# Hi and lo blocks of the heads' probabilities in one buffer, one transposing transfer of 4096 columns, and new orders on every engine

**Profile.** The page is one execution under the profiler, slowest core; times in us unless marked ns, Lnnn a source line. Parts: engine busy times, 40 slices in busy tenths (PEclk is TensorE's granted clock), DMA queues, the critical chain, the costliest instruction groups (busy, mean ns, idle before and its releaser), DMA issues.

```text
span 1153.4 us, 38860 instructions
## 1 busy us (share of the span) xinstructions
PE 1067.4 (93%) x14872; PEld 881.4 (76%) x14872; DVE 1045.6 (91%) x2911; ACT 1057.2 (92%) x3145; POOL 950.6 (82%) x1734
## 2 busy tenths in 40 slices
PE   4589999999999999999999999999999999999864
PEld 3467888888888878788878878887888888888642
DVE  4469999999999999999999999999999999999861
ACT  3479999999999999999999999999999999999852
POOL 3778998998988889898989889888988899898421
PEclk9889999999999999999999999999999999999985
DMA  5369999999999999999999999999999999999861
GB/s 148 65 110 147 180 175 172 187 184 172 175 184 175 164 177 182 170 183 172 175 180 174 177 182 171 172 184 184 167 175 184 178 182 168 183 179 156 140 121 40
DMA packets 643515, 190.07 MB, mean 165 GB/s; under 512 B 607232, under 2 KB 643328, under 8 KB 643328
## 3 DMA queue, kind: packets, MB, share of 16 engines
q1 hardware_dynamic: 642560, 187.24, 93.6%
q10 hardware_dynamic: 768, 0.33, 0.1%
HBM read 19.73 MB, written 16.78 MB: 32 GB/s over the span
## 4 chain that ended last, share of the span: by engine, by line
ACT 32%; DVE 32%; DMA 16%; PE 11%; issue 3%; POOL 3%; SPq 1%; DVEq 0%; POOLq 0%
DMA x<-in_x 9%; DMA h_t<-h_rows 5%; DMA mix_t<-mix_rows 3%; PE ps L406 3%; PE ps L408 2%; PE ps L407 2%; DVE x L787 2%; DVE head_nmax L826 2%; ACT ps L1060 2%; DVE head_nmax L822 2%; DVE x L878 2%; ACT ps L1055 2%; ACT ps L1049 2%; ACT ps L1066 2%; ACT relu L971 1%
## 5 line engine op out<-in xcount | busy, mean ns | idle before, releaser
L406 PE MATMUL ps<-w_hi,h_t 128*128 128x256 f16 (+2 forms) x1280 | 328.3, 266 | 31.1 <-DMA h_t<-h_rows 21.5
L407 PE MATMUL ps<-w_lo,h_t 128*128 128x256 f16 (+2 forms) x1280 | 329.9, 265 | 0.0
L408 PE MATMUL ps<-w_hi,h_t 128*128 128x256 f16 (+2 forms) x1280 | 329.7, 265 | 0.0
L406 PEld LDWEIGHTS ps<-w_hi,h_t 128*128 128x128 f16 x1280 | 125.4, 98 | 59.3 <-DMA h_t<-h_rows 26.9
L408 PE MATMUL ps<-h_t,w_lo 128*128 128x256 f16 x512 | 139.6, 273 | 0.0
L407 PE MATMUL ps<-h_t,w_hi 128*128 128x256 f16 x512 | 139.6, 273 | 0.0
L406 PE MATMUL ps<-h_t,w_hi 128*128 128x256 f16 x512 | 139.6, 273 | 0.0
L408 PEld LDWEIGHTS ps<-w_hi,h_t 128*128 128x128 f16 x1280 | 125.8, 98 | 14.3
L407 PEld LDWEIGHTS ps<-w_lo,h_t 128*128 128x128 f16 x1280 | 126.5, 99 | 12.4
L406 PEld LDWEIGHTS ps<-v_hi,head_t_hi 128*128 128x128 f16 x1024 | 82.5, 96 | 13.5 <-issue 4.2
L406 PE MATMUL ps<-v_hi,head_t_hi 128*128 128x33 f16 x1024 | 90.4, 178 | 1.3 <-issue 1.2
(11 more groups left out here) (181 smaller groups left out, 4445.4 us busy)
## 6 DMA issues: line engine op xcount, KB each, us to landing
x<-in_x SPq DMA_DIRECT2D x64, 256.0 KB, 3.3
out<-x SPq DMA_DIRECT2D x64, 256.0 KB, 2.6
h_t<-h_rows SPq DMA_TRANSPOSE x256, 3.8
head_t_hi<-head_hi SPq DMA_TRANSPOSE x64, 4.5
head_t_lo<-head_lo SPq DMA_TRANSPOSE x64, 6.1
mix_t<-mix_rows SPq DMA_TRANSPOSE x64, 3.5
w_f<-in_w_o SPq DMA_DIRECT2D x1, 256.0 KB, 3.8
w3t_f<-in_w_t SPq DMA_DIRECT2D x1, 256.0 KB, 3.8
```

Source lines behind the costliest of these rows:

```text
L406: pe.matmul(o, lh, rh, start=start, stop=False)
L407: pe.matmul(o, lh, rl, start=False, stop=False)
L408: return pe.matmul(o, ll, rh, start=False, stop=stop)
```

**Starting point.**

- time, median of 3 runs: 1150.78 us (1149.5 to 1151.24)
- the profiled execution: its time, its span: 1155.16 us, 1153.4 us
- PE busy: 1067.4 us (93%)
- DVE busy: 1045.6 us (91%)
- ACT busy: 1057.2 us (92%)
- POOL busy: 950.6 us (82%)
- DMA, share and rate over the span: queue 1: 93.6%, mean 165 GB/s
- chain that ended last: ACT 32%, DVE 32%, DMA 16%, PE 11%

**Reference program.**

```python
h = jnp.maximum(_layernorm(x, axis=-1), 0.0)
x = x + _L0_gnn_ref(h, adj, L0_gnn_W, L0_gnn_a)     # graph attention, 128 outputs, and its features beside it
h = jnp.maximum(_layernorm(x, axis=-1), 0.0)
x = x + _L1_gnn_ref(h, adj, L1_gnn_W, L1_gnn_b)     # deg * (x Wi + b) + A (x Wj)
h = jnp.maximum(_layernorm(x, axis=-1), 0.0)
x = x + _L2_gnn_ref(h, adj, ...)                    # attention, see below
h = jnp.maximum(_layernorm(x, axis=-1), 0.0)
x = x + _L3_gnn_ref(h, adj, L3_gnn_W, L3_gnn_a_src, L3_gnn_a_dst)   # graph attention, 256 outputs

# the third layer, 8 heads of 32 features:
scores = jnp.einsum('bhqd,bhkd->bhqk', q, k) * scale
scores = jnp.where(mask, -jnp.inf, scores)
attn = jax.nn.softmax(scores, axis=-1)
out = jnp.einsum('bhqk,bhkd->bhqd', attn, v)
return out @ Wo.T + bo
```

**Patch.** The hi and lo halves lie in one buffer, and one transfer turns both. The pieces of all engine lists but SyncE's own stand in another order (SyncE's differs only by the merged transfer), some pieces have another part number where the list was begun at another place, PSUM banks are assigned anew, and waits follow the new orders. The diff, cut:

```diff
-        head_hi = pair("head_hi", [P, QUADS, BANK], F16)
-        head_lo = pair("head_lo", [P, QUADS, BANK], F16)
-        head_t_hi = pair("head_t_hi", [P, QUADS * GROUP * KC, P], F16)
-        head_t_lo = pair("head_t_lo", [P, QUADS * GROUP * KC, P], F16)
+        head_half = pair("head_half", [P, 2, QUADS, BANK], F16)
+        head_t = pair("head_t", [P, 2 * QUADS * GROUP * KC, P], F16)
...
-            def move_heads_hi(g):
-                sp.wait_ge(keep_head_2_done, g + 1)
-                sp.dma_start(head_t_hi[g % 2][:, :, :], head_hi[g % 2][:, :, :].rearrange("p a n -> p (a n)"), transpose=True).then_inc(move_heads_hi_done[g % 2], 16)
-
             def move_heads_lo(g):
-                sp.wait_ge(split_head_2_done, g + 1)
-                sp.dma_start(head_t_lo[g % 2][:, :, :], head_lo[g % 2][:, :, :].rearrange("p a n -> p (a n)"), transpose=True).then_inc(move_heads_lo_done[g % 2], 16)
+                sp.wait_ge(split_head_1_done, g + 1)
+                sp.dma_start(head_t[g % 2][:, :, :], head_half[g % 2][:, :, :, :].rearrange("p h a n -> p (h a n)"), transpose=True).then_inc(move_heads_lo_done[g % 2], 16)
...
             def store_x(g):
-                sp.wait_ge(update3_1_done, g + 1)
+                sp.wait_ge(update3_0_done, g + 1)
                 sp.dma_start(out_groups[g], x[g % XBUF][:, :, :]).then_inc(x_moved[g % XBUF], 16)
...
@@ VectorE's list @@
             def slot(at):
+                at(5, split_head_3)
+                at(6, invert_heads_1)
+                at(3, update1)
+                at(6, invert_heads_0)
+                at(6, head_norm_1)
                 at(6, head_norm_0)
-                at(6, head_norm_1)
-                at(5, head_max_2)
+                at(5, head_max_1)
+                at(6, split_out_1)
                 at(6, split_out_0)
-                at(6, split_out_1)
                 at(3, stats2_0)
-                at(5, split_head_3)
-                at(5, split_head_1)
+                at(3, stats2_1)
+                at(5, split_head_0)
                 at(0, stats0_1)
                 at(0, stats0_0)
-                at(3, stats2_1)
+                at(3, mean_var2)
                 at(0, mean_var0)
-                at(3, mean_var2)
+                at(5, split_head_2)
+                at(5, split_head_1)
                 at(1, row_max0)
...
-                at(7, inv_sum3)
                 at(1, update0_1)
...
+                at(7, inv_sum3)
                 at(2, update1_own)
+                at(7, update3_1)
                 at(7, update3_0)
-                at(5, invert_heads_0)
-                at(7, update3_1)
-                at(2, update1)
-                at(5, invert_heads_1)
```

More of the change, by code:

```diff
@@ L21 @@
 BANK = 512
-FOLD = [0, 1, 2, 3]
+FOLD = [0, 1, 2, 5]
 EPS = 1e-5
@@ L152, in build @@
         ps = [ctx.enter_context(nc.psum_tensor(f"ps{k}", [P, BANK], F32)) for k in range(BANKS)]
[L153 to L174, removed]
+        f0_ps = ps[3]
+        r0_ps = ps[4]
+        p0_ps = ps[1]
+        s0_ps = ps[3]
+        mj_ps = ps[1]
+        mi_ps = ps[4]
+        ag_ps = ps[3]
+        q_ps = ps[1]
+        k_ps = ps[2]
+        v_ps = ps[0]
+        sc0_ps = ps[5]
+        sc1_ps = ps[6]
+        sc2_ps = ps[7]
+        sc3_ps = ps[2]
+        sh0_ps = ps[4]
+        sh1_ps = ps[1]
+        pr_ps = ps[4]
+        f30_ps = ps[3]
+        f31_ps = ps[7]
+        r3_ps = ps[3]
+        p3_ps = ps[0]
+        s3_ps = ps[0]
         sc_ps = [sc0_ps, sc1_ps, sc2_ps, sc3_ps]
@@ L195, in build @@
         shift0_done = sem("shift0_done")
-        norm0_1_done = sem("norm0_1_done")
+        norm0_0_done = sem("norm0_0_done")
         rows_hi0_done = sem("rows_hi0_done")
@@ L234, in build @@
         shift2_done = sem("shift2_done")
-        norm2_0_done = sem("norm2_0_done")
+        norm2_1_done = sem("norm2_1_done")
         rows_hi2_done = sem("rows_hi2_done")
@@ L251, in build @@
         head_max_1_done = sem("head_max_1_done")
-        head_max_2_done = sem("head_max_2_done")
+        head_exp_1_done = sem("head_exp_1_done")
         head_exp_2_done = sem("head_exp_2_done")
@@ L263, in build @@
         split_head_3_done = sem("split_head_3_done")
-        move_heads_hi_done = [sem(f"move_heads_hi_done_{k}") for k in range(2)]
         move_heads_lo_done = [sem(f"move_heads_lo_done_{k}") for k in range(2)]
@@ L283, in build @@
         shift3_done = sem("shift3_done")
-        norm3_1_done = sem("norm3_1_done")
+        norm3_0_done = sem("norm3_0_done")
         rows_hi3_done = sem("rows_hi3_done")
@@ L288, in build @@
         feat3_0_done = sem("feat3_0_done")
-        keep_feat3_0_done = sem("keep_feat3_0_done")
         feat3_1_done = sem("feat3_1_done")
+        keep_feat3_1_done = sem("keep_feat3_1_done")
         logit_rows3_done = sem("logit_rows3_done")
@@ L299, in build @@
         gat_sum3_done = sem("gat_sum3_done")
-        update3_1_done = sem("update3_1_done")
+        update3_0_done = sem("update3_0_done")
         def run(slot):
@@ L442, in feat0 @@
                 pe.wait_ge(move0_done[g % 2], 16 * (g // 2) + 16)
-                if g >= 7:
-                    pe.wait_ge(update3_1_done, g - 6)
+                if g >= 1:
+                    pe.wait_ge(update0_1_done, g)
+                if g >= 2:
+                    pe.wait_ge(update1_done, g - 1)
                 for b in range(GROUP):
@@ L454, in logit_rows0 @@
                 pe.wait_ge(keep_feat0_done, g + 1)
+                if g >= 5:
+                    pe.wait_ge(split_out_0_done, g - 4)
                 logit_rows(r0_ps, g0[g % 2], 130).then_inc(logit_rows0_done, 1)
@@ L505, in make_query @@
                     pe.wait_ge(w_split, W_TURN.index("q") + 1)
-                pe.wait_ge(move2_done[g % 2], 16 * (g // 2) + 16)
                 if g >= 2:
-                    pe.wait_ge(split_out_0_done, g - 1)
+                    pe.wait_ge(split_out_1_done, g - 1)
                 for e in range(KC):
@@ L520, in make_key @@
                     pe.wait_ge(w_split, W_TURN.index("k") + 1)
+                pe.wait_ge(move2_done[g % 2], 16 * (g // 2) + 16)
                 if g >= 1:
-                    pe.wait_ge(split_head_1_done, g)
+                    pe.wait_ge(split_head_3_done, g)
                 for e in range(KC):
@@ L526, in make_key @@
                     for c in range(KC):
-                        last = triple(k_ps[:, e * GROUP * P:(e + 1) * GROUP * P].rearrange("p (b n) -> p b n", b=GROUP), w_hi[:, c, COL_WK + e * P:COL_WK + (e + 1) * P],
+                        triple(k_ps[:, e * GROUP * P:(e + 1) * GROUP * P].rearrange("p (b n) -> p b n", b=GROUP), w_hi[:, c, COL_WK + e * P:COL_WK + (e + 1) * P],
                                       w_lo[:, c, COL_WK + e * P:COL_WK + (e + 1) * P], h2_t[g % 2][:, c:GROUP * KC:KC, :],
                                       h2_t[g % 2][:, GROUP * KC + c::KC, :], start=False, stop=(c == KC - 1))
-                last.then_inc(make_key_done, 1)
             def make_value(g):
@@ L534, in make_value @@
                     pe.wait_ge(w_split, W_TURN.index("v") + 1)
-                if g < graph_groups - 2:
-                    pe.wait_ge(update1_done, g + 3)
+                if g >= 3:
+                    pe.wait_ge(update3_0_done, g - 2)
                 for b in range(GROUP):
@@ L560, in head_sum_0 @@
             def head_sum_0(g):
[L561 to L568, removed]
-                                  start=True, stop=True)
-                last.then_inc(head_sum_0_done, 1)
-            def head_sum_1(g):
                 if g < graph_groups - 3:
@@ L576, in head_sum_1 @@
                     c, a = h // QUADS, h % QUADS
+                    j = (a * GROUP + 0) * KC + c
+                    last = triple(sh0_ps[:, h * (DH + 1):(h + 1) * (DH + 1)], head_t[g % 2][:, j, :], head_t[g % 2][:, QUADS * GROUP * KC + j, :], v_hi[g % 2][:, 0, h, :], v_lo[g % 2][:, 0, h, :],
+                                  start=True, stop=True)
+                last.then_inc(head_sum_0_done, 1)
+            def head_sum_1(g):
+                pe.wait_ge(move_heads_lo_done[g % 2], 16 * (g // 2) + 16)
+                for h in range(HEADS):
+                    c, a = h // QUADS, h % QUADS
                     j = (a * GROUP + 1) * KC + c
-                    last = triple(sh1_ps[:, h * (DH + 1):(h + 1) * (DH + 1)], head_t_hi[g % 2][:, j, :], head_t_lo[g % 2][:, j, :], v_hi[g % 2][:, 1, h, :], v_lo[g % 2][:, 1, h, :],
+                    last = triple(sh1_ps[:, h * (DH + 1):(h + 1) * (DH + 1)], head_t[g % 2][:, j, :], head_t[g % 2][:, QUADS * GROUP * KC + j, :], v_hi[g % 2][:, 1, h, :], v_lo[g % 2][:, 1, h, :],
                                   start=True, stop=True)
@@ L585, in project_0 @@
                 pe.wait_ge(move_out_done[g % 2], 16 * (g // 2) + 16)
+                if g < graph_groups - 5:
+                    pe.wait_ge(leaky0_0_done, g + 6)
                 for c in range(KC):
@@ L600, in feat3_0 @@
```

(133 more changed lines are left out.)

41 lines of the change are left out of this document (6 added, 35 removed).

**Predicted.** ScalarE's busy time was taken as the floor, with only 7 to 11 us of idle time to win in the middle; about half back gave 1150.8 - 5 = 1146 us, range 1137 to 1162 us.

**Effect.** New time over old: 0.9959, so close to no change.

| | before | after |
|---|---|---|
| median (range), 13 runs each | 1151.24 us (1149.5 to 1158.06) | 1147.91 us (1144.55 to 1152.04) |
| ratio, 95% interval | | 0.9959, 0.9943 to 0.9976 |

The kernel is 0.41% faster, with an interval of 0.24 to 0.57%. By the ratio that is 4.7 us.

The account below looks back on a forecast made before the run.

Parts of the forecast that it names:

- The main cause: Middle turns: the new order gives slack, expected to win back about half of ScalarE's idle time, some 5 us.
- ScalarE's busy time is a floor: Middle: ScalarE, 197.92 us busy in 200 us, loses no instruction, so only its 0.7 to 1.0% idle time can be won.
- slack to VectorE's wait for the load of x: Middle: VectorE waited 10.5 us in 700 us for this load, issued behind the store; the new order can give slack.
- The place: The gain comes in the middle of the kernel; start and end were left as they are.
- the single transfer should be hidden: Heads' transposing transfer each turn: the merged transfer fits the added room of about 1.6 us.
- four more pieces of 0.4 us: Between the last split of the heads and the first inversion: 21 pieces become 25, about 1.6 us more for the transfer.
- 11 pieces and now 12: Between the last update of x and the statistics: 11 pieces stood there before, 12 after the change.
- ScalarE's idle time of 7 to 11 us: Middle: 0.7 to 1.0% idle over the roughly 1050 us of 64 turns, the most that can be won.
- The way to the slower side: Late merged transfer holds its queue: 0.2 us a turn, 13 us over 64 turns, about 1164 us; slower by over 0.2%: chance 0.33.
- The issue was foreseen as about 4.4 us: SyncE, each turn: one issue takes about the sum of hi and lo, 1.61 and 2.81 us.
- About half of ScalarE's idle time: Middle: about half of the 7 to 11 us of idle time comes back, some 5 us.

**Why the prediction was right, and where it was not.**

The forecast was 1146 us, a gain of about 5 us, all from the waits of the middle. Measured were 1147.91 us and a ratio of 0.9959, or 4.7 us. Direction and size held. The size came out in part by luck: the orders gave more than was put down, and the merged transfer took part of it back.

**The main cause held.** The forecast said that no engine gets less work, that ScalarE's busy time is a floor, and that the new orders give slack to VectorE's wait for the load of x, which is issued behind the store of the turn before. In the traces that wait fell from 10.5 to 2.6 us in 700 us, and ScalarE's wait behind the maximum that follows it in VectorE's list from 6.0 us to none. The test is the load issued one turn earlier. It takes this wait out of the old orders alone and gives a ratio of 0.9952, as much as the whole change; in the new orders the same line leads to 0.9945, hardly further than the 0.9959 without it. What this leaves open is about 2 us: the new orders with two transfers reached 0.9931, and no run shows whether the part beyond 0.9952 is noise or another gain of the orders. The Trainium skill, page "Perfetto Trace Analysis", section "Optimization Strategy", says to take the gaps of the engine that is to be improved and to follow each to the semaphore it waits on and to the instruction that sets it. The traces agree: ScalarE's 6.0 us of waiting led by way of VectorE to a transfer.

**The place held, roughly.** The forecast left start and end as they are. With 16 of the 64 groups the two kernels took 356.39 and 355.15 us, 1.2 us apart; about 3.4 us come from the further 48 turns. One pair of full traces said otherwise: first store at 119.28 us before and at 113.38 us after. But the kernel before on 16 groups, with the same instructions up to there, issued it at 115.09 us.

**Missed: "the single transfer should be hidden".** The room for the transfer was counted in pieces of VectorE's list between the last split of the heads and the first inversion; four more pieces of 0.4 us gave 1.6 us more, and the transfer was put down at nothing. The new orders with two transfers took 1143.61 us, ratio 0.9931, against 0.9959 with one: the merge costs about 3 us (0.28%, interval 0.03 to 0.53%). The one who waits is TensorE, which multiplies the turned tile between those two pieces: it idled 12.5 us for the heads with one transfer and 0.2 us with two. The single transfer landed 8.4 us after its issue began, the later of the two halves of before 6.1 us, 2.3 us more, against 1.6 us of added room. So the sum was about +3 us for the merge and about -8 us for the orders (0.69% of 1150.28 us), not 0 and -5.

**Two readings were a little off.** Between the last update of x and the statistics the forecast counted 11 pieces and now 12. The lists have 10 and now 12, so the slack grew by two pieces and not by one: about 0.8 us at the forecast's 0.4 us each, where the longest wait for the load had been 1.2 us. And ScalarE's idle time of 7 to 11 us was taken from two stretches of 200 us; from 200 to 1000 us it is 9.1 us in all, about 12 us over 1050 us.

**Missed in its size: what the longer transfer does in an order that was not made for it.** The way to the slower side was 0.2 us a turn, 1164 us. With the merge alone, in the old orders, the kernel took 1201.94 us: 0.69 us a turn, with TensorE waiting 24.6 us in 700 us for the transfer, VectorE 27.9 us behind TensorE and ScalarE 20.9 us behind VectorE. The issue was foreseen as about 4.4 us and took 4.9 us.

**Not foreseen: idle time came back elsewhere.** About half of ScalarE's idle time was to be recovered. In the one trace of the kernel after it is not lower: from 200 to 1000 us it is 9.8 us, against 9.1 us before. ScalarE's waits for VectorE's maximum are gone, but its longest waits are now for TensorE. TensorE idled 25.7 us in all for the turned `mix` tile, before 5.9 us:

```profile
  DMA mix_t<-mix_rows: 5.9, 12
```

```profile
  DMA mix_t<-mix_rows: 25.7, 39
```

The turn with the longest of these waits was 3 us longer than the others. How much the others cost is not shown; with two transfers in the new orders TensorE still idled 17.5 us for this tile, and that kernel was the fastest. The kernel before with the early load alone shows what was to be had: 3.8 us of idle time on ScalarE.

**What to carry to other kernels.**

Where several engines are over 95% busy in a fixed order, look for the wait that the fullest engine inherits, follow it back to a transfer, and ask first whether that transfer can simply be issued earlier: here one line did as much as the whole change. Merging two transfers saved nothing here, as the issue of one took as long as that of the two; it only made the first half wait for the second, and in the old orders, where TensorE took up the later half about 1 us after its landing, that cost 4.4%. Before a gain is put down to the start of a kernel, run both versions on fewer groups: two executions of the same instructions were 4.2 us apart there.

**What was not expected of the hardware.**

In one turn with a late transfer the granted clock of TensorE was low as well, and the turn lost more than the wait. In the trace of the kernel after this turn took 19.6 us, from the store at 690.11 us to the one at 709.71 us. Its waits, 690 to 712 us:

```profile
ACT leaky L1097 <- PE ps L404: 3.3, 1, 3.3
DVE x L863 <- PE ps L397: 3.1, 1, 3.1
...
PE ps L395 <- DMA mix_t<-mix_rows: 2.0, 1, 2.0
```

The transfer of the `mix` tile was issued at 693.40 us and landed 6.0 us later, where the median is 3.6 us. Why it was late is not known; the merged transfer was issued behind it, at 696.76 us, and in the kernel before the latest of these transfers took 5.2 us. TensorE stood idle from 697.46 to 699.46 us. Windows of 1 us:

```profile
core 0: us, PE busy (x) PEld busy (x) DVE busy (x) ACT busy (x) POOL busy (x), PEclk, DMA share, GB/s
698.00:699.00 1.00, 0.00 (x0) 0.00 (x0) 0.94 (x2) 1.00 (x5) 1.00 (x3) 1.00 1.42 162
699.00:700.00 1.00, 0.54 (x4) 0.46 (x5) 0.00 (x0) 0.61 (x2) 0.30 (x1) 0.84 0.95 209
700.00:701.00 1.00, 1.00 (x7) 0.69 (x6) 0.00 (x0) 0.00 (x0) 0.92 (x2) 0.50 1.27 290
...
702.00:703.00 1.00, 1.00 (x6) 0.63 (x4) 0.90 (x2) 0.08 (x1) 0.00 (x0) 0.50 1.27 290
703.00:704.00 1.00, 1.00 (x61) 0.75 (x64) 0.97 (x4) 1.00 (x4) 0.00 (x0) 0.95 0.74 156
```

and two of TensorE's matmuls, one before and one behind the idle time:

```profile
697.18 0.27 PE L397 MATMUL ps<-w_hi,h_t 128*128 128x258 f16 x1
700.33 0.42 PE L397 MATMUL ps<-w_hi,mix_t 128*128 128x256 f16 x1
```

The granted clock was still 1.00 while TensorE stood idle. It fell after the work had begun again, to 0.50, which is 1.2 instead of 2.4 GHz, and was back at 1.00 from 704 us. At the low clock a matmul of about the same size took 0.42 instead of 0.27 us, and ScalarE and VectorE, which needed these results, each waited over 3 us for TensorE. All 100 us windows of the kernel before from 200 to 1000 us show a granted clock of 1.00. The rows show the order, idle time first and the low clock behind it; that the one caused the other was not tried.
